# Half-height score matmuls and a split causal mask in a four-layer transformer kernel

## What was changed

Scores of both layers use half of the array's rows. Each head's three bf16 parts lie in 48 rows of one half (rows 0 to 47 or 64 to 111), with 6 or 3 rows for the maxima behind them, and consecutive score matmuls alternate between the halves, each into its own PSUM bank. The mask of a diagonal block, 128 rows before, is two matmuls of 64 rows in the half of its scores, from a copy of identity and mask in each half. The zeroing of the third layer's keys on GpSimd goes away; stacks and maxima are loaded one half at a time. `MERGE` is the same. The diff, cut to its core:

```diff
-        HB = {1: [(arena[:, 0:2048], arena[:, 2048:4096]), (w0[:, 0:2048], arena[:, 10240:12288]),
-                  (wide0[:, 0:2048], arena[:, 12288:14336])],
-              2: [(w0[:, 0:2048], arena[:, 14336:18432]), (wide0[:, 0:2048], arena[:, 10240:14336]), (wA[:, 0:2048], arena[:, 0:4096])]}
+        HB = {1: [(arena[:, 0:2048], arena[:, 2048:3072]), (w0[:, 0:2048], arena[:, 10240:11264]),
+                  (wide0[:, 0:2048], arena[:, 12288:13312])],
+              2: [(w0[:, 0:2048], arena[:, 14336:16384]), (wide0[:, 0:2048], arena[:, 10240:12288]), (wA[:, 0:2048], arena[:, 0:2048])]}
         HD = {1: 4, 2: 8}
         HJ = {1: 4, 2: 2}
         HG = {1: 32, 2: 16}
-        HR = {1: 108, 2: 102}
+        HM = {1: 6, 2: 3}
...
         def kof(lay, h):
-            return h % 8 // 4 * 4 + h // 8 if lay == 1 else h
-
-        def quad(n):
-            return (0, 2, 1, 3)[n]
+            return h % 8 // 4 * 2 + h // 8 % 2 if lay == 1 else h // 2
+
+        def qof(lay, h):
+            return h % 8 if lay == 1 else h // 2
+
+        def half_of(lay, h):
+            return h // 16 if lay == 1 else h % 2
+
+        def rows_of(lay, h, with_max):
+            o = 64 * half_of(lay, h)
+            return slice(o, o + 48 + (HM[lay] if with_max else 0))
+
+        def turn(lay, j):
+            return (0, 2, 1, 3)[j] if lay == 1 else j
 
         def tile_of(lay, n):
             if lay == 1:
                 hf, r = n // 4, n % 4
                 return [(8 * j + 4 * hf + r, 2 * j + hf) for j in range(4)]
-            return [(4 * quad(n) + j, 4 * quad(n) + j) for j in range(4)]
+            return [(4 * n + j, 4 * n + j) for j in range(4)]
 
         def tops_of(lay):
             if lay == 2:
-                return [((4 * quad(n) + j, t, 0),) for n in range(4) for j in range(4) for t in range(4)]
+                return [((4 * n + j, t, 0),) for n in range(4) for t in range(4) for j in range(4)]
             todo = []
-            for g in (0, 8, 16, 24, 4, 12, 20, 28):
-                todo += [((g + j, t, 0),) for t in (3, 2) for j in range(4)]
-                todo += [((g + j, 1, 0), (g + j + 1, 1, 2 * P)) for j in (0, 2)]
-                todo.append(tuple((g + j, 0, j * P) for j in range(4)))
+            for pair in ((0, 16), (8, 24), (4, 20), (12, 28)):
+                for t in (3, 2):
+                    todo += [((g + j, t, 0),) for j in range(4) for g in pair]
+                todo += [((g + j, 1, 0), (g + j + 1, 1, 2 * P)) for j in (0, 2) for g in pair]
+                todo += [tuple((g + j, 0, j * P) for j in range(4)) for g in pair]
             return todo
 
         def place(lay, h):
+            if lay == 2:
+                return 8 * (h // 8) + 4 * (h % 2) + h % 8 // 2
             return HG[lay] // 2 * (h % 8 // 4) + 4 * (h // 8) + h % 4
...
                     pe.wait_ge(*p_sba.at(3, 7))
                     pe.wait_ge(*xadd.at("wo", 3, 1))
                     pe.wait_ge(*s_exp.at(3, 7, 1))
-                pe.wait_ge(*stack_in[b].at(lay, "k", lay - 1))
+                pe.wait_ge(*stack_in[b].at(lay, "k", 1))
                 i, bank = b % NBUF, maxb(lay, b, n)(*u)
                 for h, t, o in tops_of(lay)[n]:
                     k = (t + 1) * P if CAUSAL[lay] else T
-                    m = mm(bank[:, o:o + k], HQ[lay][i][0:96, h % 8, t * P:(t + 1) * P], HK[lay][i][0:96, kof(lay, h), 0:k],
+                    r = rows_of(lay, h, False)
+                    m = mm(bank[:, o:o + k], HQ[lay][i][r, qof(lay, h), t * P:(t + 1) * P], HK[lay][i][r, kof(lay, h), 0:k],
                            True, not CAUSAL[lay])
                     if CAUSAL[lay]:
-                        m = mm(bank[:, o + k - P:o + k], mdiagT, identb, False, True)
+                        r = rows_of(lay, h, False).start
+                        r = slice(r, r + 64)
+                        for c in range(2):
+                            e = o + k - P + 64 * c
+                            m = mm(bank[:, e:e + 64], W["mdiagc"][r, c, :], W["identc"][r, c, 64 * c:64 * c + 64], False, c == 1)
                 m.then_inc(*mx_mm.up(lay, b, n))
...
                     pe.wait_ge(*s_exp.at(3, 7, 1))
                 for w in scoreb.free(*u):
                     pe.wait_ge(*w)
-                pe.wait_ge(*stack_in[b].at(lay, "k", lay - 1))
+                pe.wait_ge(*stack_in[b].at(lay, "k", 1))
                 pe.wait_ge(*max_in[n // (4 if lay == 1 else 2)][b].at(lay))
-                g, _ = tile_of(lay, n)[j]
+                g, _ = tile_of(lay, n)[turn(lay, j)]
                 q0_, bank, causal = kb * P if CAUSAL[lay] else 0, scoreb(*u), CAUSAL[lay]
-                m = mm(bank[:, 0:T - q0_], HK[lay][i][0:HR[lay], kof(lay, g), kb * P:(kb + 1) * P],
-                       HQ[lay][i][0:HR[lay], g % 8, q0_:T], True, not causal)
+                r = rows_of(lay, g, True)
+                m = mm(bank[:, 0:T - q0_], HK[lay][i][r, kof(lay, g), kb * P:(kb + 1) * P],
+                       HQ[lay][i][r, qof(lay, g), q0_:T], True, not causal)
                 if causal:
-                    m = mm(bank[:, 0:P], identb, mdiagT, False, True)
+                    r = slice(r.start, r.start + 64)
+                    for c in range(2):
+                        w = 64 * c + 64
+                        m = mm(bank[:, 0:w], W["identc"][r, c, :], W["mdiagc"][r, c, 0:w], False, c == 1)
                 m.then_inc(*ex_mm.up(lay, b, s, j))
...
                 for j in range(4):
-                    _, gv = tile_of(lay, n)[j]
-                    m = mm(acc[32 * j:32 * j + HD[lay] + 1, q0_:T], HV[lay][i][:, kb, gv, :], pb(lay, b, s, j)[:, 0:T - q0_],
+                    k = turn(lay, j)
+                    _, gv = tile_of(lay, n)[k]
+                    m = mm(acc[32 * k:32 * k + HD[lay] + 1, q0_:T], HV[lay][i][:, kb, gv, :], pb(lay, b, s, j)[:, 0:T - q0_],
                            kb == 0, kb == 3)
...
-            def clr(lay, b):
-                if lay == 2:
-                    po.wait_ge(*(pv_mm.at(1, b + 1, 31) if b else wo_mm.at(3, 1)))
-                    po.memset(HK[2][b].rearrange("p g c -> p (g c)").bitcast(F32), 0.0).then_inc(*kz_done.up(b))
...
                     if i:
                         sy.wait_ge(*kn_turned.at(3, 3))
                 else:
-                    sy.wait_ge(*kz_done.at(b))
-                sy.dma_start(HK[lay][i][96:HR[lay], :, :], d[f"kone{lay}"].bitcast(BF16)).then_inc(*kone_in[i].up(lay))
+                    sy.wait_ge(*(pv_mm.at(1, (3, 1, 3)[b], 31) if b else wo_mm.at(3, 1)))
+                for r in (48, 112):
+                    src = d[f"kone{lay}"].bitcast(BF16)
+                    sy.dma_start(HK[lay][i][r:r + src.shape[0], :, :], src).then_inc(*kone_in[i].up(lay))
...
-                sy.dma_start(HQ[lay][i][0:96], qd.rearrange("(r g) c -> r g c", g=8)).then_inc(*stack_in[b].up(lay, "q"))
-                sy.wait_ge(*part_k[b].at(lay, nj - 1, 2))
                 w = 96 // nj
                 for j in range(nj):
-                    sy.dma_start(HK[lay][i][w * j:w * j + w, 8 * j:8 * j + 8, :],
-                                 kd[8 * w * j:8 * w * j + 8 * w, :].rearrange("(r g) c -> r g c", g=8)).then_inc(*stack_in[b].up(lay, "k", j))
+                    sy.dma_start(HQ[lay][i][64 * j:64 * j + w], qd[8 * w * j:8 * w * j + 8 * w, :].rearrange("(r g) c -> r g c", g=8)) \
+                        .then_inc(*stack_in[b].up(lay, "q", j))
+                sy.wait_ge(*part_k[b].at(lay, nj - 1, 2))
+                for j in range(nj):
+                    src, dst = kd[8 * w * j:8 * w * j + 8 * w, :], HK[lay][i][64 * j:64 * j + w]
+                    if lay == 1:
+                        src, dst = src.rearrange("(r h q) c -> r h q c", h=2, q=4)[:, :, 2 * j:2 * j + 2, :], dst.rearrange("r (h q) c -> r h q c", h=2)
+                    else:
+                        src = src.rearrange("(r g) c -> r g c", g=8)
+                    sy.dma_start(dst, src).then_inc(*stack_in[b].up(lay, "k", j))
 
             def mxT(lay, b, hf):
-                i, dr, g = b % NBUF, HDR[lay][f"m{hf}"][b], HG[lay] // 2
+                i, dr, g = b % NBUF, HDR[lay][f"m{hf}"][b], HG[lay] // 4
                 sy.wait_ge(*part_done.at(lay, b, 2 + hf))
-                sy.dma_start(dr.rearrange("s r c -> r s c"), mpart(lay, b, hf)[0:g, :, :]).then_inc(*part_m[b].up(lay, hf))
+                for j in range(2):
+                    sy.dma_start(dr[j].rearrange("s r c -> r s c"), mpart(lay, b, hf)[g * j:g * j + g, :, :]).then_inc(*part_m[b].up(lay, hf))
                 mpart.give((lay, b, hf), part_m[b].now())
                 sy.wait_ge(*part_m[b].at(lay, hf))
-                sy.dma_start(HQ[lay][i][96:HR[lay], 4 * hf:4 * hf + 4, :], dr.rearrange("s (j g) c -> (s j) g c", g=4)) \
-                    .then_inc(*max_in[hf][b].up(lay))
+                for j in range(2):
+                    sy.dma_start(HQ[lay][i][64 * j + 48:64 * j + 48 + HM[lay], 4 * hf:4 * hf + 4, :],
```

(39 more changed lines are left out.)

## What the kernel has to compute

```python
# second layer (lay 1): 16 heads of 8, each split in two halves of 4 -> 32 score maps per batch, causal
q1, q2 = (q[..., :half], q[..., half:]);  k1, k2 = ...;  v1, v2 = ...
a1 = _causal_attn(q1, k1, v1, scale, mask)     # softmax(where(mask, q k^T * scale, min)) v
a2 = _causal_attn(q2, k2, v2, scale, mask)
y = jnp.concatenate([a1 - lp * a2, a1 + lp * a2], axis=-1)
# third layer (lay 2): 16 heads of 8 -> 16 score maps per batch, no mask
scores = jnp.einsum('bhqd,bhkd->bhqk', Q, K) / np.sqrt(Hd)
attn = jax.nn.softmax(scores, axis=-1)
out = jnp.einsum('bhqk,bhkd->bhqd', attn, V)
```

## Baseline

| what | value |
|---|---|
| median of 3 runs | 1415.8 us (1412.41 to 1416.05) |
| the profiled execution's own time | 1412.6 us |
| its span | 1410.8 us |
| TensorE busy | 1217.2 us (86%), 9238 matmuls |
| VectorE busy | 900.2 us (64%) |
| ScalarE busy | 696.4 us (49%) |
| GpSimd busy | 336.6 us (24%) |
| chain that ended last | PE 69%, issue 12%, DVE 10% |

### Profiler output for the unedited kernel

The page is one execution under the profiler, slowest core; times in us unless marked ns, Lnnn a source line. Parts: engine busy times, 40 slices in busy tenths (PEclk is TensorE's granted clock), DMA queues, the critical chain, the costliest instruction groups (busy, mean ns, idle before and its releaser), DMA issues.

```text
span 1410.8 us, 23823 instructions
## 1 busy us (share of the span) xinstructions
PE 1217.2 (86%) x9238; PEld 709.5 (50%) x9238; DVE 900.2 (64%) x1863; ACT 696.4 (49%) x1678; POOL 336.6 (24%) x349
## 2 busy tenths in 40 slices
PE   7958557788867796699999999946899999999999
PEld 4436235656435564356666776713444332333665
DVE  4788443444535867467767787724657887887475
ACT  2464236765624540155555555422566666666621
POOL 2322450000270304621301041072232441111000
PEclk9978788999977985699999999976999999999998
DMA  8100212441110110232532347320123134000000
GB/s 239 34 1 1 68 42 66 126 135 53 29 40 6 53 44 25 89 106 64 151 107 86 107 120 202 100 62 19 40 58 85 25 79 91 4 2 28 2 8 23
DMA packets 71468, 92.41 MB, mean 66 GB/s; under 512 B 9846, under 2 KB 55670, under 8 KB 69766
## 3 DMA queue, kind: packets, MB, share of 16 engines
q1 hardware_dynamic: 67260, 82.50, 20.9%
q0 software_dynamic: 4096, 8.40, 2.0%
HBM read 62.10 MB, written 28.77 MB: 64 GB/s over the span
## 4 chain that ended last, share of the span: by engine, by line
PE 69%; issue 12%; DVE 10%; another core or an unknown queue 3%; ACT 3%; POOL 2%; DMA 0%; SPq 0%; DVEq 0%; ACTq 0%; POOLq 0%
PE psB L428 34%; PE psA L428 29%; PE psB L432 5%; PE psA L432 2%; ACT pbuf L1795 1%; DVE mx L1462 1%; POOL slots_x L1934 1%; DVE st L1170 1%; DVE pbuf L1183 1%; DVE arena L1090 1%; ACT pbuf L1709 1%; POOL sq L1913 0%; DVE pbuf L1191 0%; DVE st L1173 0%
## 5 line engine op out<-in xcount | busy, mean ns | idle before, releaser
L1795 ACT ACTIVATE pbuf<-psA 128x512 f32<-128x512 f32 (+3 forms) x768 | 351.8, 489 | 258.6 <-PE psA L428 204.9
L1462 DVE TENSOR_REDUCE mx<-psA 128x1 f32<-128x512 f32 (+3 forms) x520 | 326.3, 660 | 103.9 <-PE psA L428 80.5
L428 PE MATMUL psA<-arena 64*64 64x128 f32 (+6 forms) x1504 | 166.0, 300 | 23.7 <-issue 15.5
L1709 ACT ACTIVATE pbuf<-psA,st,rq 128x128 f32<-128x128 f32 x256 | 113.5, 459 | 96.7 <-DVE st L1173 88.7
L428 PE MATMUL psB<-pbuf,arena 128*64 128x128 f32 (+4 forms) x1536 | 137.6, 403 | 16.7 <-ACT pbuf L1721 12.2
L428 PEld LDWEIGHTS psA<-arena 64*64 64x64 f32 (+3 forms) x1504 | 89.7, 142 | 90.7 <-ACT pbuf L1795 36.2
L428 PE MATMUL psA<-arena,w 96*128 96x512 bf16 (+4 forms) x320 | 113.2, 411 | 1.3 <-issue 0.7
L428 PE MATMUL psA<-w_mdiagT,w_identb 128*128 128x128 bf16 x512 | 111.4, 225 | 0.0
L1851 POOL CAST arena<-tF 16x512 bf16<-16x512 f32 (+2 forms) x24 | 14.5, 605 | 324.0 <-DVE tF L1471 251.6
L428 PE MATMUL psB<-xf,wA 128*128 128x128 f32 x624 | 90.7, 289 | 0.8 <-DVE xf L1328 0.8
L428 PE MATMUL psA<-w,arena 102*128 102x512 bf16 (+5 forms) x272 | 82.6, 338 | 1.3 <-ACT pbuf L1795 0.9
(11 more groups left out here) (317 smaller groups left out, 2253.2 us busy)
## 6 DMA issues: line engine op xcount, KB each, us to landing
wA<-in_moe SPq DMA_DIRECT2D x39, 576.0 KB
wA<-in_moe SPq DMA_DIRECT2D x39, 256.0 KB, 3.0
slots_x<-wA SPq DMA_DIRECT2D x20, 256.0 KB, 3.7
slots_y<-tH SPq DMA_DIRECT2D x18, 256.0 KB, 3.7
wA<-slots_x SPq DMA_DIRECT2D x15, 256.0 KB, 3.9
arena<-stack1k SPq DMA_DIRECT2D x4, 768.0 KB, 6.5
arena<-stack2k SPq DMA_DIRECT2D x8, 384.0 KB, 7.5
stack1q<-arena SPq DMA_DIRECT2D x4, 384.0 KB, 3.8
```

Of the source, the lines that this page charges most:

```text
L428: return pe.matmul(out, lhsT, rhs, start=start, stop=stop, skip_group_check=True)
L1462: dv.tensor_reduce(m[:, t, h:h + c], maxb(lay, b, n)("mx", lay, b, n)[:, 0:c * k].rearrange("p (c k) -> p c k", c=c), AX.X, ALU.max) \
L1709: a = ac.activation(sm[:, k, :], S[:, P * k:P * k + P], ACT.Exp, bias=st[:, 4 + k:5 + k], scale=rq(b)[:, 4 * h + k, kv, x:x + 1], accum_ou ...
L1795: ac.activation(pb(lay, b, s, j)[:, 0:T - q0_], scoreb("ex", lay, b, s, j)[:, 0:T - q0_], ACT.Exp, bias=0.0, scale=1.0) \
```

## Timing with the edit

The edit cost 3.7% of the run time.

The changed kernel took 1468.3 us (median of 10 runs, 1454.0 to 1480.7) against 1414.3 us for the kernel before: the ratio is 1.037, 95% interval 1.033 to 1.041. The profiled execution took 1476.3 us, 0.5% above that median, so its spans are read as shares and as differences between stages rather than to the microsecond.

The account below looks back on a forecast made before the run. The prediction took TensorE as the limit in the second layer, with VectorE's maxima close behind in the third. It summed -64 + 27 + 25 - 12 = -24, or -28 with masks partly overlapped: 1388 us, between 1345 and 1425.

Parts of the forecast that it names:

- The step that failed: Second and third layer: matmuls priced by start-to-start distances, 0.22 us per 512-column score and 0.06 us per mask.
- Halves side by side: Second layer's scores: 141 us of streaming at best halved when two halves run at once, 64 us taken off.
- Masks as twice as many short matmuls: Diagonal masks: 1024 (61 us) become 2048 short matmuls taking 88 us, 27 us more, none if the halves overlap well.
- Changes of tile form: Around each expert block: entering another tile form costs 0.09 us extra, 250 to 300 changes, 25 us more.
- The third layer, 12 us off: Third layer's 512 scores: 113 us, halved 56, of which a quarter to a third is expected, 12 us off.
- The limit it named: Third layer: VectorE, busy 34 of 40 us, makes a faster TensorE wait for maxima, leaving at most 6 of 40.
- The rival named for slower: Masks and form changes: each mask half costs 0.06 us, changes dearer; 62 and 30 back, 1432 us; slower overall 0.21.
- The sum: Whole kernel: -64 + 27 + 25 - 12 = -24 us, or -28 with masks partly overlapped, giving 1388 us.

## Review

### Why the prediction was wrong

It said 1388 us, faster, and the kernel took 1468. The main cause of the measured outcome is the granted clock of TensorE. Score and mask matmuls that work on fewer of the array's rows let it fall: over the launch from 0.909 to 0.868, that is from 257 to 389 us at 1.2 GHz in place of 2.4. At the low level each microsecond does half the work. TensorE was busy in 128 of the 132 us more, which makes 64 us, and the two profiled spans differ by 64. The gain that was forecast did not reach the time either: TensorE's busy time at full clock fell by 20 us, and its idle time rose by 20, from 193.6 to 213.3. Two runs show the part of the clock from both sides. With the score and mask matmuls of the kernel before merely cut from 96 or more to 66 rows, same count, order, columns and tile form, the clock was 0.878 and the time 2.2% longer (1.4 to 2.9%). With the changed kernel's own stream put back to full height the clock was 0.921 and the time 1431 us, although nothing ran side by side any more. That second run also put the changes of tile form back; what these add to the loss of clock stays open, as no run has them at full height.

Point by point:

- The step that failed was to price all terms with distances read at full clock and to carry that clock over to the new kernel. The windows it rested on had a granted clock of 1.00 with 96 to 108 rows and 128-row masks at work; the same columns over 48 to 64 rows did not keep it. The mean over the second layer fell from 0.95 to 0.89 and over the third from 1.00 to 0.91. In the third, 40 us with TensorE busy throughout had clock 0.68, where 40 such us had 1.00 before.
- Halves side by side, 64 us off in the second layer: right in mechanism. Two 512-column scores took 0.40 us together, where one alone takes 0.38. In full-clock terms the scores fell from 155.5 to 104.4 us, so 51.
- Masks as twice as many short matmuls, 27 us more: they rose from 118.7 to 150.4 us, so 32. About right.
- Changes of tile form, 25 us from 250 to 300 changes in the second layer. The trace has 324 more, each at a median of 0.09 to 0.10 us above the same matmul without the change. That makes 31 us, partly hidden in waits: expert blocks, transposes and projections between the scores went from 175 to 190 us. The Trainium skill, TensorEngine Tiling (Array Packing), Key Properties, says that changing the tiling mode, not just the tile, drains the engine; the trace agrees as far as each such change has a cost, that 0.09 to 0.10 us.
- The third layer, 12 us off. The scores gained 13 us in full-clock terms, but the step forgot that its transposes, norms and projections are of full height too: 142 more changes of form gave 10 us back. The limit it named, waits for VectorE's maxima, did appear, 3.0 us in 170 us of the stage in place of 0.4, but the waits for ScalarE's exponentials were larger, 4.4 us in place of 0.5.
- The rival named for slower, 1432 us, had masks and changes of form dearer than forecast. It had the right sign and the wrong reason: with the masks left out of both kernels the half-height scores still cost 50 to 57 us, 1423.8 us against 1366.9 by the medians.

The sum was -28 us and had no term for the clock. Measured at full clock, scores, masks, the other matmuls with the changes of form, values and the third layer give about -51 + 32 + 15 + 1 - 3 = -6; the gain at equal clock was already nearly gone, since the scores' saving met doubled masks, changes of form and idle time. The masks are not what ate it: with the masks left out of both kernels, TensorE's busy time at full clock fell by 19 us and its idle time rose by 20, from 196.9 to 216.7. What stays open is what makes the idle time. Eight of the 20 us lie in the third layer in both pairs, where TensorE waited more for exponentials and maxima; no run takes the waits or the changes of form away alone.

### What to carry to other kernels

A matmul's price is its columns divided by the clock, and here the clock changed with the kernel. Before packing small matmuls into half of the array, ask what the granted clock does in the stage when fewer rows work. Check by cutting only the rows of the present kernel, before rewriting layouts; here that test alone showed +2.2%. And compare kernels by span times mean granted clock as well as by span: where the products agree and the spans do not, look at the clock first. The product is a coarse measure: for two kernels with the same matmuls, 96 or more and 66 rows, it differed by 14 us (1282 and 1268), and between the kernel before and the changed one it hid 20 us less work behind 20 us more idle time. So split the span into busy time at either level and idle time before saying that nothing was saved.

### What the runs showed of the hardware

- The granted clock fell with the rows at work, at equal busy time. Two kernels with the same matmuls were busy for 39.3 and 39.7 of the same 40 us, with scores over 96 to 102 rows at clock 1.00 and over 66 rows at 0.83; over the third layer the means were 1.00 and 0.94, over the launch 0.909 and 0.878. With scores cut to 48 rows and masks to 64, and more changes of form, the mean over the launch was 0.806, and the kernel took 1581 to 1659 us, 12 to 17% more.
- The clock fell without idle time too: in the changed kernel TensorE was busy in all of 40 us near the end of the third layer, at clock 0.68, and in the kernel before in all of 40 such us at 1.00.
- Two half-height matmuls of 512 columns in different halves and banks started 0.02 us apart and were over after 0.40 us together.
- At 0.09 to 0.10 us, a change between full height, half height and the narrow form of the values cost more than a 128-column bf16 matmul (0.06 us from start to start).
